# A two-layer graph network on one core: node work at the ends of both layers, regrouped

**Profiler page.** One profiled execution on the slowest core, in us unless ns is written; L12 is line 12 of the kernel. 1 busy time (PEld: TensorE's weight loads), 2 busy tenths in 40 slices (PEclk: granted clock), 3 DMA queues, 4 the chain that ended last, 5 costly groups with the idle time before them and its releaser, 6 DMA issues. The chain is left out here.

```text
span 8320.5 us, 117905 instructions
## 1 busy us (share of the span) xinstructions
PE 6412.9 (77%) x32336; PEld 5413.0 (65%) x32336; DVE 3574.5 (43%) x10498; ACT 2564.5 (31%) x6553; POOL 6134.3 (74%) x6474
## 2 busy tenths in 40 slices
PE   4777777777777777888777878887888788788877
PEld 3667676766777677777755656665666566666655
DVE  7766555534555434333333333333333333333333
ACT  2554444434444434444421111111111111111111
POOL 3777777777777777777757777777777777777776
PEclk6555555555555555555578888888888888888888
DMA  4333223323322332333322222222222222222222
GB/s 115 71 71 69 63 63 63 63 63 63 63 63 63 63 64 71 81 79 80 83 72 78 81 84 82 81 83 84 83 81 84 84 79 84 84 84 80 83 84 70
DMA packets 481288, 631.59 MB, mean 76 GB/s; under 512 B 247063, under 2 KB 323358, under 8 KB 480172
## 3 DMA queue, kind: packets, MB, share of 16 engines
q0 software_dynamic: 206336, 427.94, 20.2%
q1 hardware_dynamic: 223248, 170.56, 8.6%
q10 hardware_dynamic: 51100, 25.89, 1.1%
HBM read 597.99 MB, written 25.90 MB: 75 GB/s over the span
## 5 line engine op out<-in xcount | busy, mean ns | idle before, releaser
L456 POOL DMA_INDIRECT at_rows_all<-hv,dst_i x3224 | 3053.1, 947 | 1106.9 <-issue 963.4
L1419 POOL DMA_INDIRECT co_h_src<-h,co_src_i x3224 | 3055.7, 948 | 1037.8 <-issue 1015.9
L804 PE MATMUL at_ps_agg<-at_shares_uw,at_rows_all 128*128 128x80 f32 x6448 | 1553.1, 420 | 995.5 <-DVE at_shares_uw L586 990.9
L804 PEld LDWEIGHTS at_ps_agg<-at_shares_uw,at_rows_all 128*128 128x128 f32 x6448 | 1403.0, 321 | 1132.0 <-DVE at_shares_uw L586 1110.3
L1484 DVE TENSOR_TENSOR co_msg<-co_ps_f,co_h_src 128x512 f32<-128x512 f32 x806 | 557.5, 692 | 2591.9 <-issue 1237.5
L1608 ACT ACTIVATE co_hid<-co_ps_hid,co_b_sb 128x512 f32<-128x512 f32 x806 | 553.8, 687 | 3361.2 <-PE co_ps_hid L1543 3361.1
L1566 PE MATMUL co_ps_agg<-co_share,co_msg 128*128 128x64 f32 x6448 | 962.9, 298 | 750.0 <-DVE co_msg L1484 749.4
L807 PE MATMUL at_ps_agg<-at_shares_uw,at_ones 128*128 128x80 f32 x6448 | 1492.2, 410 | 0.0
L912 ACT ACTIVATE at_ps_z<-at_shares_uw,at_rows_all 128x80 f32<-128x80 f32 x3224 | 871.1, 316 | 1984.9 <-DMA at_rows_all<-hv,dst_i 1715.0
L1566 PEld LDWEIGHTS co_ps_agg<-co_share,co_msg 128*128 128x128 f32 x6448 | 881.2, 212 | 846.0 <-DVE co_msg L1484 477.0
L807 PEld LDWEIGHTS at_ps_agg<-at_shares_uw,at_ones 128*128 128x128 f32 x6448 | 1421.3, 323 | 0.0
(11 more groups left out here) (164 smaller groups left out, 3138.5 us busy)
## 6 DMA issues: line engine op xcount, KB each, us to landing
co_at<-in_attr SPq DMA_DIRECT2D x403, 256.0 KB
at_rows_all<-hv,dst_i POOLq DMA_INDIRECT x3224
co_h_src<-h,co_src_i POOLq DMA_INDIRECT x3224
at_shares_uw<-u_d SPq DMA_DIRECT2D x934, 40.0 KB, 2.9
hv<-at_rows_all ACTq DMA_DIRECT2D x14, 458.5 KB, 5.4
at_rows_all<-in_xT SPq DMA_DIRECT2D x14, 448.0 KB, 4.4
at_keys<-in_x SPq DMA_DIRECT2D x14, 448.0 KB
x<-at_sign_row ACTq DMA_DIRECT2D x14, 448.0 KB, 3.1
```

The costliest lines, as they stand in the source:

```text
L456: pool.indirect_dma_start(rows[j][:, t, :], None, hv[:, :], bass.IndirectOffsetOnAxis(e["dst_i"][:, n * UNIT + t:n * UNIT + t + 1], 0)).th ...
L804: nc.tensor.matmul(sums_of(n)[:, 0, t // each], rows[j][:, t, 0:D], share[q][:, t, :], start=t % each == 0, stop=t % each == each - 1)
L1419: pool.indirect_dma_start(h_src[q][:, t, :], None, h1[:, :], bass.IndirectOffsetOnAxis(src_i[q][:, t:t + 1], 0)).then_inc(gathered[2 * q + ...
```

**Timings so far.**

| what | value |
|---|---|
| median of 3 runs | 8320.81 us |
| profiled execution | 8322.05 us, span 8320.5 us |
| TensorE | busy 6412.9 us (77%) |
| GpSimd | busy 6134.3 us (74%), nearly all gathers |
| VectorE | busy 3574.5 us (43%) |
| ScalarE | busy 2564.5 us (31%) |

**Reference program.**

```python
# layer 0, attention
h = x @ kernel
logits = leaky_relu((concat([h[src], h[dst]]) @ kernel_attention)[:, 0], 0.2)
scores = exp(clip(logits, -2.0, 2.0))
alpha = scores / segment_sum(scores, src)[src]
x = layernorm(x + segment_sum(h[dst] * alpha[:, None], src))
# layer 1, convolution
C = 0.5 * (cos(edge_weight * (pi / 10.0)) + 1.0)
Wf = (tanh(edge_attr @ W_f1 + b_f1) @ W_f2 + b_f2) * C[:, None]
agg = segment_sum((x @ W_in)[src] * Wf, dst)
x = layernorm(x + tanh(agg @ W_out + b_out) @ W_lin + b_lin)
```

**Patch.** In layer 0 the 13th step and the 14th (`QUICK`) have fewer empty slots between their stages, so that the 13th takes eight slots. The load of a step's x is issued six sets later in SyncE's order. The 14th step is normalised on VectorE (subtract, multiply) in place of ScalarE. The reduction that finds the widest window moves ahead of the last addition. In layer 1 the last closing step is divided: three blocks run from turn 197 on, before the last edge, and four after it; the four have b_lin added to x1 ahead of time by VectorE in place of a bias matmul in each block, and are normalised on VectorE. The closing step before it is drained when the three blocks begin.

```diff
@@ -68,6 +68,8 @@
+NODE_PARTS = [(NB * u, NB, 0) for u in range(NODE_STEPS - 1)] + [(NODE_BLOCKS - NB, 3, 0), (NODE_BLOCKS - 4, 4, 3)]
+LAST_PART = len(NODE_PARTS) - 1
@@ -174,6 +176,24 @@
+def part_rows(table, u):
+    first, blocks, _ = NODE_PARTS[u]
+    return table[first * P:(first + blocks) * P, :].rearrange("(b p) c -> p b c", p=P)
+def part_blocks(u):
+    _, blocks, at = NODE_PARTS[u]
+    return range(at, at + blocks)
+def part_banks(u):
+    _, blocks, at = NODE_PARTS[u]
+    return [slice(a, b) for a, b in ((at, min(4, at + blocks)), (max(4, at), at + blocks)) if a < b]
@@ -312,6 +332,7 @@
+        LOAD_LATER, QUICK = 6, (NODE_STEPS - 2, NODE_STEPS - 1)
@@ -422,8 +443,8 @@
...
-                if n in update_at:
-                    load_x(update_at[n])
+                if n - LOAD_LATER in update_at:
+                    load_x(update_at[n - LOAD_LATER])
...
@@ -685,10 +710,18 @@
...
-                yield
+                if u not in QUICK:
+                    yield
                 dve.wait_ge(dve_updated, done + 6)
-                nc.vector.scalar_tensor_tensor(out=shift[:], in0=mv[:, :, 0], scalar=-1.0, in1=rstd[:], op0=ALU.mult,
-                                               op1=ALU.mult).then_inc(dve_updated, 1)
+                if u < NODE_STEPS - 1:
+                    nc.vector.scalar_tensor_tensor(out=shift[:], in0=mv[:, :, 0], scalar=-1.0, in1=rstd[:], op0=ALU.mult,
+                                                   op1=ALU.mult).then_inc(dve_updated, 1)
+                else:
+                    dve.wait_ge(x1_stored, 16 * u)
+                    for b in range(NB):
+                        last = nc.vector.tensor_scalar(x1_step[:, b], y_step[:, b], mv[:, b, 0:1], rstd[:, b:b + 1],
+                                                       ALU.subtract, ALU.mult)
+                    last.then_inc(dve_updated, 1)
...
@@ -737,22 +770,22 @@
...
+            for _ in step:
+                pass
+            nc.vector.tensor_reduce(widest[:, 0:1], spread[:].rearrange("p k h -> p (k h)"),
+                                    mybir.AxisListType.X, ALU.max).then_inc(widest_ready, 1)
             bend(REAL_SETS - 1)
             shares(REAL_SETS - 1)
             add(REAL_SETS - 2)
-            add(REAL_SETS - 1)
-            for _ in step:
-                pass
-            for _ in update(NODE_STEPS - 1):
-                pass
-            nc.vector.tensor_reduce(widest[:, 0:1], spread[:].rearrange("p k h -> p (k h)"),
-                                    mybir.AxisListType.X, ALU.max).then_inc(widest_ready, 1)
             dve.wait_ge(ka_ready, 2)
             nc.vector.tensor_reduce(widest_row[:], ps_base[0:1, 0:2 * P].rearrange("p (k x) -> p k x", k=2),
                                     mybir.AxisListType.X, ALU.max).then_inc(widest_ready, 1)
             dve.wait_ge(widest_ready, 2)
             nc.vector.tensor_scalar(e["fits0"][:], widest_row[:, 0:1], float(WIN0), None, ALU.is_lt)
             nc.vector.tensor_scalar(e["fits"][:], widest_row[:, 1:2], float(WIN), None, ALU.is_lt).then_inc(widest_ready, 1)
+            add(REAL_SETS - 1)
+            for _ in update(NODE_STEPS - 1):
+                pass
             dve.wait_ge(widest_ready, 3)
...
@@ -826,20 +859,25 @@
...
+                if u == NODE_STEPS - 1:
+                    pe.wait_ge(widest_ready, 2)
...
-                for _ in range(10):
+                for _ in range(4 if u in QUICK else 10):
                     yield
-                pe.wait_ge(act_updated, 4 * u + 3)
+                if u < NODE_STEPS - 1:
+                    pe.wait_ge(act_updated, 4 * u + 3)
+                else:
+                    pe.wait_ge(dve_updated, 7 * u + 7)
...
-                pe.wait_ge(act_updated, 4 * u + 4)
+                pe.wait_ge(act_updated, 4 * u + (4 if u < NODE_STEPS - 1 else 3))
...
@@ -939,20 +977,24 @@
...
-                for _ in range(6):
+                for _ in range(2 if u in QUICK else 6):
                     yield
...
-                for _ in range(3):
+                for _ in range(2 if u in QUICK else 3):
                     yield
...
-                reached(act, x1_stored, 16 * u)
-                for b in range(NB):
-                    last = nc.scalar.activation(x1_step[:, b], y_step[:, b], ACT.Identity, bias=shift[:, b:b + 1],
-                                                scale=rstd[:, b:b + 1])
-                last.then_inc(act_updated, 1)
-                yield
-                act.wait_ge(act_updated, 4 * u + 3)
+                done = 4 * u + 2
+                if u < NODE_STEPS - 1:
+                    reached(act, x1_stored, 16 * u)
+                    for b in range(NB):
+                        last = nc.scalar.activation(x1_step[:, b], y_step[:, b], ACT.Identity, bias=shift[:, b:b + 1],
+                                                    scale=rstd[:, b:b + 1])
+                    last.then_inc(act_updated, 1)
+                    if u not in QUICK:
+                        yield
+                    act.wait_ge(act_updated, done + 1)
+                    done += 1
                 act.dma_start(node_rows(x1, u, D), x1_step).then_inc(x1_stored, 16)
...
@@ -987,9 +1029,9 @@
                 if n in update_at:
                     step = update(update_at[n])
                 next(step, None)
-            grow(REAL_SETS - 1)
             for _ in step:
                 pass
+            grow(REAL_SETS - 1)
             for _ in update(NODE_STEPS - 1):
                 pass
             act.wait_ge(x1_stored, 16 * NODE_STEPS)
@@ -1368,12 +1412,31 @@
...
-            step = finish(GROUPS, GROUPS * (2 * FINISH_TURNS) + 2 * FINISH_AT)
+            step = finish(GROUPS, 2 * AFTER)
             for it in range(AFTER, TURNS):
                 turn(it, False, it == TURNS - 1)
+                if it == SHORT_AT:
+                    for _ in step:
+                        pass
+                    step = finish(LAST_PART - 1, 2 * SHORT_AT)
                 next(step, None)
             for _ in step:
                 pass
...
@@ -1401,12 +1464,12 @@
...
-                sp.dma_start(xs[:], node_rows(x1, g, D)).then_inc(x1_in, 16)
+                sp.dma_start(xs[:, cols_of(g)], rows_of(x1, g)).then_inc(x1_in, 16)
+                if isinstance(g, int) and g == LAST_PART - 1:
+                    sp.dma_start(xs[:, cols_of(LAST_PART)], rows_of(x1, LAST_PART)).then_inc(x1_in, 16)
...
@@ -1497,31 +1560,44 @@
...
                 dve.wait_ge(pe_finished, g * 2 + 2)
-                dve.wait_ge(x1_in, g * 16 + 16)
+                if isinstance(g, int) and g == LAST_PART - 1:
+                    dve.wait_ge(x1_in, (LAST_PART + 1) * 16)
+                elif not ends_all(g):
+                    dve.wait_ge(x1_in, g * 16 + 16)
                 dve.wait_ge(act_finished, g * 3 + 1)
-                for b in BANKS:
+                for b in banks_of(g):
                     last = nc.vector.tensor_tensor(y[:, b], ps_n[:, b], xs[:, b], ALU.add)
...
-                yield
+                if not isinstance(g, int):
+                    yield
...
                 dve.wait_ge(dve_finished, g * 5 + 5)
-                nc.vector.scalar_tensor_tensor(out=shift[:], in0=mv[:, :, 0], scalar=-1.0, in1=rstd[:], op0=ALU.mult,
-                                               op1=ALU.mult).then_inc(dve_finished, 1)
+                if ends_all(g):
+                    for b in blocks_of(g):
+                        last = nc.vector.tensor_scalar(out_rows[:, b], y[:, b], mv[:, b, 0:1], rstd[:, b:b + 1],
+                                                       ALU.subtract, ALU.mult)
+                    last.then_inc(dve_finished, 1)
+                else:
+                    nc.vector.scalar_tensor_tensor(out=shift[:, of], in0=mv[:, of, 0], scalar=-1.0, in1=rstd[:, of], op0=ALU.mult,
+                                                   op1=ALU.mult).then_inc(dve_finished, 1)
...
@@ -1530,7 +1606,13 @@
...
             add(REAL_STEPS - 1, 0)
-            for _ in finish(NODE_STEPS - 1, REAL_STEPS):
+            dve.wait_ge(x1_in, (LAST_PART + 1) * 16)
+            dve.wait_ge(out_weights_in, 80)
+            late = xs[:, cols_of(LAST_PART)]
+            nc.vector.tensor_tensor(late, late, bl[:].unsqueeze(1).to_broadcast([P, len(blocks_of(LAST_PART)), D]), ALU.add
+                                    ).then_inc(shifted, 1)
+            dve.wait_ge(shifted, 1)
+            for _ in finish(LAST_PART, REAL_STEPS):
                 pass
...
@@ -1574,26 +1656,28 @@
...
-                for b in BANKS:
+                first = (NODE_PARTS[g][0] - NODE_PARTS[g][2]) * P if isinstance(g, int) else g * (NB * P)
+                for b in banks_of(g):
                     last = nc.tensor.matmul(ps_n[:, b, :].rearrange("p b c -> p (b c)"), wo[:],
-                                            aggT[:, bass.ds(g * (NB * P) + b.start * P, (b.stop - b.start) * P)],
```

(115 more changed lines are left out.)

1 line of the change is left out of this document (removed).

**Estimate beforehand.** GpSimd's gathers were taken to pace both layers, with a serial tail of node work after each layer's last gather. 8320.8 - 9.7 (layer 0) - 11.9 (layer 1) gave about 8299 us, range 8290 to 8309.

**After the run.** Run time stayed within half a per cent, down by 0.21%.

The kernel takes 8304.71 us, the median of 13 runs (8301.78 to 8309.83), against 8320.81 before (13 runs, 8316.24 to 8329.01): ratio 0.9979, 95% interval 0.9971 to 0.9986, that is 12 to 24 us less. The profiled execution took 8304.86 us, its span is 8303.2 (before 8320.5).

What follows compares the result with a forecast made beforehand.

Steps and rivals of the forecast that it cites:

- the shorter serial end of layer 1: Layer 1's tail after its last gather: about 12.7 us saved, less about 0.8 for three blocks among the last gathers.
- first product: Layer 1's end: four blocks in place of seven shorten the output matmuls from 3.3 to about 1.9 us.
- second: Second product at layer 1's end: 10.2 us with bias matmuls, 2.9 for four blocks without; 7.3 saved.
- normalising: Layer 1's end: four blocks on VectorE take about 0.9 us in place of 2.8; with the shift, 2 us saved.
- The store: Layer 1's end: the smaller store gives perhaps 0.5 us.
- The three blocks among the last gathers: Layer 1: the three blocks that now run among the last gathers cost about 0.8 us.
- Layer 0: Layer 0's tail: 8.4 us from an earlier y and 1.3 from normalising on VectorE, together about 9.7 us saved.
- with the 13th step done in eight slots it ends before the last set: Layer 0's end: transposes start at about 4205.3, y comes at about 4211.2 in place of 4219.64: 8.4 us.
- The transposes of the 14th step: Layer 0's end: TensorE's transposes take 5.5 us up to the denominators.
- Normalising on VectorE: Layer 0's end: replacing ScalarE's 2.8 us for seven blocks gives another 1.3 us.
- The rival: Bunched 13th step and extra products stall the last gathers some 24 us: about 8323 us; chance of slower 0.03.

**Why the prediction was right, and where it was not.**

**The main cause of the outcome is the shorter serial end of layer 1.** From the last aggregate addition to the end it took 29.39 us before and 15.54 after, and 15.5 to 16.0 in five traces with the whole new layer 1; the forecast was 12.7 us less, the measured 13.85. Its terms held: first product 3.32 to 2.05 us (1.9 forecast), second 10.2 to 2.08 (2.9 forecast), normalising 2.80 to 1.11 (0.9 forecast, though four sevenths of the 1.90 us that it went by are 1.1). The store was undersized: from its issue to the end 7.2 us before and 6.1 after, 1.05 gained where 0.5 had been put. With the last closing step left undivided the end was 19.86 us, with the bias product kept in the four blocks 20.17: neither the division nor the bias alone is the gain. With layer 1's part of the change alone the kernel took 8312.29 us against 8321.81, with layer 0's part alone 8318.09, which its spread does not tell from no gain.

**The three blocks among the last gathers cost nothing**, where 0.8 us had been charged. Their second product took 4.4 us in the first trace, and in none of the six traces that have them was a gather behind it late by 0.35 us or more.

**Layer 0 gave 4.4 us and not 9.7 (means of the traces); the step that failed was "with the 13th step done in eight slots it ends before the last set", which was put at no price.** It does end before, and y, the sum that the 14th step normalises, follows the last accumulator addition after 7.36 us in place of 13.1 to 15.2; the forecast knew only the trace with 15.2. But the last addition slid from 13.5 us after the last gather to between 16.3 and 17.3, in five traces. In the step's last slot ScalarE waits 4.1 us for a product that TensorE begins only 1.5 us into that wait, and ScalarE also prepares the sets: it takes up the last set 5.4 to 6.4 us after the last gather in place of 2.9 to 3.0. With that eviction one slot later it took it up after 2.9 us again. The addition then came after 12.2 us, and the whole stretch from the last gather to layer 1 took 37.8 us in place of 42.0 to 42.9 with eight slots and 46.1 to 48.2 before. Of the 4.2 us of that gain 2.5 are ScalarE's wait and 1.6 a TensorE clock of 0.93 in place of 0.50 under one set's sums; it is one execution, and whether that clock comes with the edit stays open. With the 13th step in its old slots, and the rest of the change kept, the stretch took 48.9 us in one execution, because the change also drains that step ahead of the last set: without the eight slots the rest gains nothing.

**The transposes of the 14th step were undersized by 0.6 us.** They were taken at 5.5 us from the trace before, where the granted clock was 0.91 in the first half of them (4211.24 to 4214.00 us) and 0.50 in the second; after, all ran at 0.50, and from the addition to the denominators it took 6.92 us where 6.35 was forecast.

**Normalising on VectorE gave 1.1 us in layer 0 where 1.3 was forecast**: its seven operations took 1.89 us, against 2.80 and the shift before.

**Layer 1 before its last edge took 4.6 us longer in the profiled execution, and that is within what one kernel shows by itself.** The same old kernel took 4045.1, 4048.8 and 4051.8 us for that stretch in three executions, the same new kernel 4044.2 and 4053.3. The single stalls behind closing steps sum to 4.2, 6.7 and 13.5 us in the one and 9.4 and 6.8 in the other. They come where a closing step's second product runs wholly at TensorE's low clock and takes 10.2 us: all 50 such products of the eleven traces were followed by one, and none of the 74 that took under 9.3 us. Which closing steps are hit differs from execution to execution: of the first 13 products 4, 3 and 7 ran wholly at the low clock in the three traces of the kernel before. The Trainium skill, page "TensorE: Matmul & The Clock Gate", Part 1, "What's actually happening", says that the number of matmuls that one and the same kernel runs at the low clock is "run-variable", by the phase of the clock gate at the kernel's start. The traces agree that it varies for one kernel; what sets it they do not show.

**The time was right in sum, and two errors of opposite sign met in it**: layer 0 gave 5.3 us less than forecast, layer 1's end with the free three blocks 1.5 more. 4.4 and 13.4 us, the means of the traces of either kind at the two ends, make 17.8, and the ratio of the runs stands for 12 to 24 (16.1 by the medians, 21.6 forecast). The rival, that the bunched work stalls the last gathers by its full length of 24 us, did not come: no gather at the end of either layer was late. The work that it named showed instead behind the last gather of layer 0, as the 2.8 to 3.8 us by which the last addition slid.

**What to carry to other kernels.**

Work that is pulled ahead of the last piece of a loop is not free because it fits the slots between the pieces: look for the engine that both need, as ScalarE here, and leave a slot between another engine's work and the stage that waits for it (worth 2.5 us here). In a serial end every block and every small product counts at its full length, and here mostly at the low clock; take out what can be added ahead, like a bias, before dividing further. When single executions of an unchanged kernel are 8 to 16 us apart, compare stretches between marks in several traces, not totals.

**What the runs showed of the hardware that was not expected.**

- The 28 small matmuls of one closing step take from 6.2 us (mean granted clock 0.93) to 10.2 us (0.50) in these traces. Behind them there were ten stalls of 0.7 to 2.2 us in one execution of the kernel before, and two in one with the same layer 1.
- The granted clock of the last product is not told by the length of the product before it: after 3.33 us of first product the undivided step's 14 matmuls ran at 1.00 and took 1.83 us, after 3.32 us of the same product in the kernel before 28 ran at 0.50 and took 10.20, and after 2.05 us of it the divided step's 8 ran at 0.50 and took 2.08.
